# Two-layer attention model on one core: last stage in token halves, experts as forty half units, shared first, fold at the second layer's start

### What is the reference?

```python
x = x + xattn0(layernorm(x), ctx, mask)      # x: 16 x 56 x 256, ctx: 16 x 1500 x 128
x = x + (layernorm(x) @ factors summed) / sqrt(8) + bias
x = x + xattn1(layernorm(x), ctx)            # 16 heads, rmsnorm on q and k
xt = layernorm(x).reshape(896, 256)
probs = softmax(xt @ w_router)               # 16 experts
top_w, top_i = top_k(probs, 4); top_w /= sum(top_w)
g = silu(einsum('td,edh->teh', xt, we1)) * einsum('td,edh->teh', xt, we3)
moe = einsum('teh,ehd->td', g * cw[:, :, None], we2)   # cw: top_w at top_i, else 0
shared = silu(xt @ ws1) * (xt @ ws3) @ ws2             # hidden 512 = four units of 128
x = x + shared / 5 + moe * 4 / 5
```

### What was edited?

The loads of the first context batch and of Wv and Wo of the second layer are issued in the stage between the layers. The fold is done at the start of the second attention, and y of the first eight batches at its end. The last stage takes tokens in two halves, experts as forty units of one expert and half the tokens; the four shared ones come first and add up in PSUM. Six weight buffers and five of hidden parts take the place of two. The four largest of 16 are found by `max` and `match_replace`. The loops of the experts are written out; the store is in four parts. The tables of the change, the opening of the second layer and its end, the loads, and the order of each engine in the last stage; `keep_fold(i)` copies fold bank i to `m.vo`, `values_out`, `tokens_high`, `tokens_low`, `gate`, `hidden`, `hidden_high` and `hidden_low` are the copies, splits and products of before, for one half.

```diff
-        land = sb("land", [C, S], F32)
+        land = m.land
...
-            load_land(0)
-            load_nat(0, 0)
             load_land(1)
...
             high_parts(0, 0)
-            act.wait_ge(s.ctx_lo, 1)
-            high_parts(1, 1)
-            for t in range(LAG):
-                exp(0, 0, t)
+            for i in (0, 2, 4):
+                keep_fold(i)
+            exp(0, 0, 0)
+            keep_fold(6)
+            exp(0, 0, 1)
             batches(act, body)
+            act.wait_ge(s.ctx_lo, B)
+            for i in range(KC):
+                act.wait_ge(s.y_pe, i + 1)
+                act.activation(land[:, HALF * i:HALF * i + HALF], slots[:, 0, i, 0:HALF], ACT.Copy).then_inc(s.y_act, 1)
...
-                    if t == 0 and nxt:
+                    if t == (6 if b == 0 else 0) and nxt:
...
+            def fold(i):
+                if i >= 4:
+                    before = i - 4 if i < 6 else i - 2
+                    pe.wait_ge((s.fold_act, s.fold_dve)[before % 2], before // 2 + 1)
+                for c in range(2):
+                    last = pe.matmul(fold_bank(i)[:, D * c:D * c + D], m.wvT1[:, 2 * i + c, :], m.vo[:, 2 * i + c, :], start=True, stop=True)
+                last.then_inc(s.fold_pe, 1)
+            def values_fold(i, heads):
+                for h in heads:
+                    last = pe.matmul(slots[:, 0, i, 0:HALF], m.vo[:, h, 128 * i:128 * i + 128], m.qs[:, 0:8, h, :], start=h == 0, stop=h == H - 1)
+                return last
+            for i in range(5):
+                fold(i)
             for t in range(LAG):
                 for half in range(2):
                     scores_half(0, 0, t, half)
+            for i in range(5, 8):
+                fold(i)
             batches(pe, body)
+            pe.wait_ge(s.scaled, NT * B)
+            pe.wait_ge(s.o_done, B)
+            values_fold(0, range(0, 4))
             sums(B - 1)
+            values_fold(0, range(4, H)).then_inc(s.y_pe, 1)
+            values_fold(1, range(H)).then_inc(s.y_pe, 1)
...
+            sp.dma_start(m.land[:, :], a.ctxT[:, 0, :]).then_inc(s.ld_next, 16)
+            sp.dma_start(m.nat0[:, :, :], a.ctxN[0, :, :, :]).then_inc(s.ld_next, 16)
+            sp.dma_start(m.wvT1[:, :, :], a.wvT1).then_inc(s.ld_next, 16)
+            sp.wait_ge(s.ready, RING.index(("y", 1, 1)) + 1)
+            sp.dma_start(m.vo[:, :, :], a.wo1).then_inc(s.ld_next, 16)
+            sp.wait_ge(s.ld_next, 64)
...
+SHARED, NW, NWE, NHID, NPART = 4, 6, 3, 3, 5
+UNITS = [(e, half) for half in range(2) for e in range(SHARED)] + [(e, half) for e in range(SHARED, NEXP) for half in range(2)]
+NU = len(UNITS)
+GROUPS = [(range(0, SHARED), 0), (range(SHARED, 2 * SHARED), 1)] + [(range(u, u + 1), UNITS[u][1]) for u in range(2 * SHARED, NU)]
+SEQ = [("o", 0), ("o", 1), ("y", 0), ("t", 0), ("t", 1), ("y", 1), ("W", 0), ("o", 2), ("o", 3), ("W", 1), ("W", 2), ("W", 3)]
+SEQ += [("t", 2), ("t", 3), ("Y", 0), ("route", 0), ("W", 4), ("W", 5), ("W", 6), ("W", 7), ("W", 8), ("Y", 1)]
+for u in range(2 * SHARED + 1, NU):
+    SEQ += [("W", u), ("Y", u - 7)]
+SEQ += [("Y", len(GROUPS) - 1)]
...
-            sp.dma_start(wvT[:, :, :], a.wvT1).then_inc(s.ld_wv, 16)
-            sp.dma_start(wo[:, :, :], a.wo1).then_inc(s.ld_wo, 16)
...
+            for e in range(NEXP):
+                if e >= NWE:
+                    sp.wait_ge(s.w_lo, e - NWE + 1)
+                row = (e + E) % NEXP
+                sp.dma_start(we[e % NWE][:, :], a.experts[row, :, :]).then_inc(s.ld_e, 16)
+                if e + 1 < NEXP:
+                    sp.wait_ge(s.ld_e, 16 * (e + 1))
+            for half in range(2):
+                for i in range(2):
+                    sp.wait_ge(s.add, 4 * (len(GROUPS) - 2 + half) + 2 * i + 2)
+                    tiles = slice(4 * half + 2 * i, 4 * half + 2 * i + 2)
+                    sp.dma_start(out[:, tiles, :], m.x[:, tiles, :]).then_inc(s.st_out, 16)
...
+            layer_norm_half_scalar(act, m, s, 0)
+            weights_high(0)
+            weights_high(1)
+            values_out(0)
+            tokens_high(0)
+            weights_high(2)
+            weights_high(3)
+            values_out(1)
+            gate(0)
+            hidden_high(0)
+            gate(1)
+            layer_norm_half_scalar(act, m, s, 1)
+            hidden_high(1)
+            gate(2)
+            hidden_high(2)
+            gate(3)
+            hidden_high(3)
+            tokens_high(1)
             act.wait_ge(s.logit, 2)
+            act.wait_ge(s.pad, 1)
+            act.activation(ex[:, :, 0:E], lsub[:, :, :], ACT.Exp).then_inc(s.exp, 1)
+            for u in range(4, NU):
+                gate(u)
+                hidden_high(u)
+                for e in range(4, NEXP):
+                    if u == (e if e < NW else max(2 * e - 6, e + 2)):
+                        weights_high(e)
...
+            def add_rows(g, i):
+                units, half = GROUPS[g]
+                e = UNITS[units[0]][0]
+                need(dve, s.add, added_before(g))
+                dve.wait_ge(s.y, 2 * g + i + 1)
+                for j in range(2 * i, 2 * i + 2):
+                    weight = 1.0 / (TOPK + 1.0) if e < SHARED else cw[:, 4 * half + j, e - SHARED:e - SHARED + 1]
+                    row = m.x[:, 4 * half + j, :]
+                    dve.scalar_tensor_tensor(row, bank_out(half, j), weight, row, ALU.mult, ALU.add).then_inc(s.add, 1)
...
+            def keep_best():
+                dve.wait_ge(s.exp, 1)
                 for j in range(NTT):
+                    dve.max(best[:, j, :], ex[:, j, :]).then_inc(s.best, 1)
+                dve.wait_ge(s.best, NTT)
+                dve.memset(best[:, :, TOPK:8], -1.0).then_inc(s.best, 1)
...
+            def drop_best():
+                dve.wait_ge(s.best, NTT + 1)
+                for j in range(NTT):
+                    dve.match_replace(rest[:, j, :], best[:, j, :], ex[:, j, :], 0.0).then_inc(s.rest, 1)
+            def weights():
+                dve.wait_ge(s.rest, NTT)
+                dve.tensor_tensor(sel[:, :, :], ex[:, :, 0:E], rest[:, :, 0:E], ALU.subtract).then_inc(s.rt, 1)
...
+            rows_in(0)
+            norm_sums(0)
+            norm_rows(0)
+            rows_in(1)
+            hidden(0)
+            norm_sums(1)
+            hidden_low(0)
+            hidden(1)
+            norm_rows(1)
+            hidden_low(1)
+            for u in range(2, SHARED):
+                hidden(u)
+                hidden_low(u)
+            add_rows(0, 0)
+            add_rows(0, 1)
+            logits()
+            for u in range(SHARED, NU):
+                hidden(u)
+                if u > 2 * SHARED:
+                    add_rows(u - 7, 0)
+                hidden_low(u)
+                if u > 2 * SHARED:
+                    add_rows(u - 7, 1)
+                if u == 5:
+                    keep_best()
+                if u == 6:
+                    drop_best()
+                if u == 7:
+                    weights()
+                    dve.wait_ge(s.cw, 1)
+                if u == 8:
+                    add_rows(1, 0)
+                    add_rows(1, 1)
+            for i in range(2):
+                add_rows(len(GROUPS) - 1, i)
...
+            def gates(u):
+                e, half = UNITS[u]
+                pe.wait_ge(s.w_lo, e + 1)
+                pe.wait_ge(s.x_lo, half + 1)
+                hi, lo = whi[e % NW], wlo[e % NW]
...
+            def rows_out(g):
+                units, half = GROUPS[g]
+                pe.wait_ge(s.t_act, 2 * half + 2)
+                if g == 1:
+                    pe.wait_ge(s.logit, 2)
+                need(pe, s.add, added_before(g))
+                for j in range(4):
+                    tokens = slice(TT * j, TT * j + TT)
+                    y = bank_out(half, j)
+                    for u in units:
+                        e = UNITS[u][0]
+                        if j == 0:
+                            pe.wait_ge(s.h_lo, u + 1)
+                        hi, lo = whi[e % NW][:, 512:512 + D], wlo[e % NW][:, 512:512 + D]
+                        pe.matmul(y, hlo[u % NPART][:, tokens], hi, start=u == units[0], stop=False)
+                        pe.matmul(y, hhi[u % NPART][:, tokens], lo, start=False, stop=False)
+                        last = pe.matmul(y, hhi[u % NPART][:, tokens], hi, start=False, stop=u == units[-1])
+                    if j % 2 == 1:
+                        last.then_inc(s.y, 1)
...
```

More of the change, by code:

```diff
@@ L785, in body @@
                 for t in range(NT):
+                    if b == 0 and t == 3:
+                        high_parts(1, 1)
                     if t == NT - LAG and nxt2:
@@ L865, in body, with keep_fold @@
                         normalise(b - 1)
-                    if nxt and t == 6:
+                    if nxt and t == (7 if b == 0 else 6):
                         query_low(b + 1, 1 - par)
+            def keep_fold(i):
+                dve.wait_ge(s.fold_pe, i + 1)
```

(213 more changed lines are left out.)

133 lines of the change are left out of this document (38 added, 95 removed).

### What did one profiled run look like?

How to read it: one execution, slowest core, us unless ns; L and a number is a source line. 1 busy time by engine, 2 the same in 40 slices (tenths; PEclk the granted TensorE clock), 3 DMA queues, 4 the chain that set the end, 5 groups by cost and what they waited for, 6 DMA issues and landing times. The chain is left out here.

```text
span 2282.9 us, 27314 instructions
## 1 busy us (share of the span) xinstructions
PE 2162.5 (95%) x8834; PEld 1563.0 (68%) x8834; DVE 1585.0 (69%) x2587; ACT 944.3 (41%) x2525; POOL 1354.7 (59%) x1055
## 2 busy tenths in 40 slices
PE   7899999999999999999999998799999999886998
PEld 5477777777777777777776555566666666544887
DVE  2498888988889888898875326466666666505666
ACT  2244454444444444444544143444444434312332
POOL 0187777877778777787775000677877877602221
PEclk9799999999999999999999999999999999987999
DMA  2100000000000000000011000211111111010111
GB/s 85 54 14 28 28 14 28 14 28 28 15 27 14 28 28 16 26 14 28 24 38 56 39 0 1 88 35 55 47 35 54 46 36 41 1 71 14 49 41 37
DMA packets 14437, 75.61 MB, mean 33 GB/s; under 512 B 1666, under 2 KB 2146, under 8 KB 13058
## 3 DMA queue, kind: packets, MB, share of 16 engines
q1 hardware_dynamic: 14306, 74.00, 9.8%
HBM read 73.08 MB, written 0.92 MB: 32 GB/s over the span
## 5 line engine op out<-in xcount | busy, mean ns | idle before, releaser
L476 POOL TENSOR_TENSOR l_prod<-l_prod 125x256 f32<-125x256 f32 x576 | 416.9, 737 | 283.4 <-DVE l_prod L544 282.3
L544 DVE TENSOR_TENSOR l_prod<-l_side,l_xq 125x512 f32<-125x512 f32 x576 | 394.5, 685 | 55.0 <-PE l_side L679 47.1
L814 POOL TENSOR_TENSOR l_acc<-l_acc,l_probs 125x896 f32<-125x896 f32 x160 | 345.4, 2159 | 82.5 <-ACT l_probs L776 67.0
L678 PE MATMUL l_side<-norm_lo,l_chi 128*125 128x512 f32 x768 | 387.0, 504 | 0.0
L415 ACT ACTIVATE l_probs<-l_slots,mask_bias 125x448 f32<-125x448 f32 x384 | 238.2, 632 | 353.0 <-PE l_slots L618 352.9
L834 DVE TENSOR_TENSOR l_scaled<-l_slots,rk 125x896 f32<-125x896 f32 x192 | 207.0, 1084 | 202.9 <-PE l_slots L890 200.0
L470 POOL TENSOR_TENSOR l_acc<-l_acc,l_probs 125x896 f32<-125x896 f32 x160 | 338.4, 2115 | 0.0
L397 ACT ACTIVATE l_prod_act<-l_prod_act 125x128 f32<-125x128 f32 x768 | 228.0, 298 | 235.5 <-DVE l_prod_act L544 235.5
L901 PE MATMUL l_psO<-l_probs,l_nat 125*128 125x448 f32 x768 | 319.8, 538 | 2.7 <-ACT l_probs L776 2.7
L776 ACT ACTIVATE l_probs<-l_scaled 125x896 f32<-125x896 f32 x192 | 182.7, 952 | 319.2 <-DVE l_scaled L834 295.5
L679 PE MATMUL l_side<-norm_hi,l_chi 128*125 128x512 f32 x768 | 302.8, 394 | 0.0
(11 more groups left out here) (191 smaller groups left out, 3870.9 us busy)
## 6 DMA issues: line engine op xcount, KB each, us to landing
l_nat<-in_ctxN SPq DMA_DIRECT2D x24, 750.0 KB
land<-in_ctxT SPq DMA_DIRECT2D x16, 750.0 KB, 4.1
l_land<-in_ctxT SPq DMA_DIRECT2D x16, 750.0 KB, 10.5
post_we<-in_experts SPq DMA_DIRECT2D x20, 384.0 KB, 3.0
spare<-in_ctxN SPq DMA_DIRECT2D x8, 750.0 KB
pre_wqT<-in_wqT SPq DMA_DIRECT2D x1, 2048.0 KB, 8.0
spare<-in_wo SPq DMA_DIRECT2D x1, 2048.0 KB, 7.8
mid_fac<-in_factors SPq DMA_DIRECT2D x1, 2048.0 KB, 9.1
```

Of the source, the lines that this page charges most:

```text
L476: pool.tensor_tensor(buf[:, :, 0:C // 2], buf[:, :, 0:C // 2], buf[:, :, C // 2:C], ALU.add).then_inc(s.half_sum, 1)
L544: dve.tensor_tensor(to[:, :, :], bank, xt.unsqueeze(1).to_broadcast([KT, 4, C]), ALU.mult).then_inc(s.side_dve, 1)
L678: pe.matmul(bank[0:KT, :], chi[b % 2][:, keys], m.norm_lo[:, cols], start=True, stop=False)
L814: pool.tensor_tensor(acc[:, :], acc[:, :], P[t % NP][:, :], ALU.add).then_inc(s.acc, 1)
```

### What were the times without the change?

| what | value |
| --- | --- |
| time, median of 3 runs | 2283.69 us (2280.13 to 2285.53) |
| the profiled execution: its time, its span | 2284.79 us, 2282.9 us |
| PE, DVE, POOL, ACT busy | 95%, 69%, 59%, 41% |
| last 40th parts of the span, PE busy in tenths | 9 9 8 8 6 9 9 8 |
| PE waits on a load in the last stage | 16.9 us, once |
| window 2107 to 2283 us: PE, DVE busy | 155.55 us, 114.30 us of 176 |

### Faster or slower?

The kernel now needs 3.4% less time.

The kernel takes 2204.74 us (2202.88 to 2205.92, 4 runs) against 2282.39 us: ratio 0.9658, 95% interval 0.9641 to 0.9675. That is 77.7 us less. The span of the profiled execution fell by 80.0 us, from 2282.9 to 2202.9. TensorE's busy time fell by 15.7 of them (2162.5 us before, 2146.8 after); the other 64.3 were its waits. Part of the 15.7 are products that ran at the lower granted clock before: the 32 of the fold took 9.7 us and take 7.9 now, the router's 32 took 6.1 and take 3.8, the 16 transposes in front of them 3.2 and 1.9.

A forecast was written before the change was run, and what follows sets the result against it. TensorE was taken to set the end: followed from 1988.6 us, its products end near 2203; plus 10 us for small waits and 7 for the last half unit and store, less 4, gave 2216 us, range 2202 to 2240.

The forecast's parts named there:

- Loads and fold: Second layer's start: the 9.75 us fold and its loads fit where TensorE stands, between 1425.0 and 1444.4 us.
- 4 us for the earlier start: Second attention: with the context preloaded, the value products start about 4 us earlier, an estimate.
- Opening in halves: Last stage's opening: first half's sums, normalisation and splits lie under y's second half, top four under the shared experts.
- Half units: Experts in the last stage: 480 gate products take 97.4 us and 480 row products 56.2 us on TensorE.
- VectorE keeps up: Experts' half units: VectorE needs 3.2 us against TensorE's 3.84, so it should keep up.
- The feared other way: Routed half units: 2.55 us of VectorE work stands open before each of 32, giving 2298 us; chance of slower 0.03.
- its 4 us taken off: Sum's last term: 4 us subtracted, the size estimated for the value products' earlier start with the context preloaded.
- The second half of y with its transposes: Last stage's opening: begins near 2016 us and ends, with four transposes, near 2043.
- small waits: Added to TensorE's path: 10 us for waits at the switches of halves and tables.
- the last half unit and the store: Kernel's end: 7 us added to TensorE's path for these two.
- the 17 us added on top: Added to TensorE's path: 10 us for small waits and 7 us for the last half unit and the store.

### Why was the prediction right, and which of its terms were off?

The kernel got 77.7 us faster, 2282.4 to 2204.7 us, because three stretches in which TensorE stood still were filled with products that were ready: with the loads, the fold and the first half of y moved, and nothing else, the kernel before took 31.0 us less, and with the opening of the last stage, and with the order of the experts' products, put back alone, the kernel after took 20.0 and 18.9 us more. The prediction followed TensorE's products end to end and gave 2216 us, range 2202 to 2240. The mechanism held; the sum was 11 us too high, and the result lies near the low end of the range.

- **Loads and fold.** The forecast was that the fold fits in at the second layer's start, where TensorE stands, and that the loads' wait goes. The kernel before with this part alone took 31.0 us less (2251.5 us), and its wait on the load, 16.9 us, was gone. The stretch was not as empty as the forecast had it: of 19.4 us TensorE waited 13.6 and ran score products in the rest. The forecast's 4 us for the earlier start were 5.4 (19.4 us to 14.0 between the last query and the first value product). Before, ScalarE waited 7.0 us there for the load of the second context batch, whose split stood ahead of the first exponential, and that split has left this place:

```profile
1439.80 1.46 ACT L764 ACTIVATE l_chi<-l_land 128x1500 fp32r<-128x1500 f32 x1 [7.01 <-DMA l_land<-in_ctxT]
```

- **Opening in halves.** The forecast was that norm, transposes and splits of one half lie under y of the other, and the routing under the shared experts. With the whole opening put back the kernel after took 20.0 us more, with 6.2 us of waiting for the norm, 9.4 us for the low weights, and slow products between: the router's took 6.2 us in place of 3.6.
- **Half units.** The forecast counted 480 gate products at 0.203 us and 480 row products at 0.117 us without waits, 7.69 us per expert, where before it took 8.78. From 2081.5 to 2189.2 us TensorE was busy for 107.70 of 107.70 us. With only the order of products put back, gates, gates, rows, rows, it took 18.9 us more, with 17 waits of about 1 us for the hidden's low part.
- **VectorE keeps up.** The forecast was 3.2 us of 3.84 per half unit; it was busy 79.04 of 107.70 us in that stretch, 2.82 us per half unit, since pairs of additions overlap (0.88 us for two). The feared other way, in which additions and low part, 2.55 us, stand open before each routed half unit and the kernel takes 2298 us, did not come about: the waits on low parts are 2.1 us in all. A small form of it showed with the order of products put back, where additions ahead of the low part cost some 0.2 us per expert.
- **The terms that missed.** TensorE's path was forecast to end at 2216 us and ended at 2202.9, 13.1 earlier; the time is 1.8 us longer than that span, which the sum left out, so 11.3 remain. About 3.6 of the 13.1 lie in front of the last stage, which began at 2008.4 where the forecast, with its 4 us taken off, had 2012. Three things make them up, within rounding: the 1.4 us above, 1 us less of handing over to the last stage, and 1.5 us by which the stage between the layers ended earlier. The last of these is mostly luck, a scatter between executions: its first query product starts anywhere from 1358.1 to 1359.5 us in the profiles of all seven kernels. The second half of y with its transposes took 25.9 us, not 27. From there to the end of the last product it took 164.7 us where 160, and 10 us for small waits, were forecast. TensorE waited 1.2 us at the first shared sum and 0.95 us at the last half unit, and lost 2.7 us to 15 gate products at 0.37 us behind the router: about 5 us. 7 us were added for the last half unit and the store; from the end of the last product to the end of the span there are 3.9 (2199.0 to 2202.9), where before there were 6.7 (2276.2 to 2282.9). The store in four parts is the likely reason; it was not tried by itself. Without the 17 us added on top, the sum stood at 2199, where the last product did end: partly luck too, as an earlier start and a shorter y made good the small waits.
- **The search** (`max` and `match_replace` in place of the ranks of all pairs) is the smallest part. In the order of before it gives 2.7 us, since the first gates wait for GpSimd's low parts beside it. In the order after it is worth 7.8 us (all pairs put back: 2212.5 us), as VectorE then works on the ranks between the shared half units and one low part comes 5.2 us late.

The four parts, one added and three undone, come to 31.0 + 20.0 + 18.9 + 7.8 = 77.7 us, the measured gain. That they close this well is partly luck. Each carries an uncertainty of some us, the search is worth 2.7 or 7.8 us by the order around it, and the store and the sum of the shared experts in PSUM were not separated; the parts need not add.

### What carries over to other kernels?

Where one engine is over 90% busy, look for the stages in which it is not, and lay its instructions end to end with the durations of the rows: what the sum leaves over is the most there is to gain. Where a producer chain runs over three engines, put one unit of other work between it and its consumer: here that order was worth 18.9 us, and the deeper buffers without it gave nothing. And a long chain in the chain of waits is only worth its length if no parallel one ends just before it: taking 11.5 us out of the ranks of all pairs brought 2.7.

### What did the runs show of the hardware?

**A VectorE instruction with two inputs in SBUF and a GpSimd subtraction ran one after the other.** In the kernel before, VectorE's and GpSimd's timelines around the ranks:

```profile
2092.92 3.62 DVE L1337 TENSOR_TENSOR post_cmp<-post_ex 112x2048 f32<-112x2048 f32 x1
2096.58 3.77 DVE L1339 TENSOR_TENSOR post_cmp<-post_cmp,post_tri 112x2048 f32<-112x2048 f32 x1
...
2089.91 4.49 POOL L1300 TENSOR_TENSOR post_xlo<-post_xnT,post_xhi 128x1792 fp32r<-128x1792 f32 x1 [101.13 <-ACT post_xhi L1273]
2094.36 7.69 POOL L1305 TENSOR_TENSOR post_wlo<-post_we,post_whi 128x768 fp32r<-128x768 f32 x2
```

and VectorE's in the kernel before with the search:

```profile
2088.02 3.49 DVE L1338 TENSOR_TENSOR post_sel<-post_ex,post_rest 112x128 f32<-112x128 f32 x1
```

A comparison of the same size took 2.29 us where it had started ahead of GpSimd (2088.28), and GpSimd's subtraction at 2089.91 then took 4.49 us, where it took 3.96 in the kernel before with the search. The two weight subtractions beside the ranks took 3.84 and 3.88 us, where 1.85 is the median of all twenty. With the search, a difference of 112 x 128 took 3.49 us, where the ranks' own addition of that size takes 0.29; it began at 2088.02 and ended at 2091.51, just behind GpSimd's subtraction that began at 2087.40 and lasted 3.96 us. Reductions beside them kept their 2.29 us. So the ranks had also lengthened the chain beside them: with the search TensorE's wait for the low weights was 8.6 us in place of 11.1, and these 2.5 us are nearly all of the search's 2.7. The Trainium skill, SBUF — State Buffer, section "SBUF: two separate sides", says that the pair of ports that the two share goes, between a VectorE instruction with two SBUF inputs and a GpSimd one that reads SBUF, to whichever starts first, for its whole length, and that the other blocks. By that rule the ends follow on each other in this way, and the trace agrees: the difference ended 0.15 us behind GpSimd's subtraction.

**TensorE's granted clock fell while the router's narrow products ran.** The kernel after by windows (us, busy PE, PEld, DVE, ACT, POOL, granted clock, DMA share, GB/s):

```profile
2046.00:2053.00 7.00, 5.80 (x49) 5.42 (x47) 2.31 (x5) 3.85 (x6) 2.13 (x1) 1.00 0.00 0
2053.00:2057.00 4.00, 4.00 (x34) 3.99 (x33) 1.05 (x3) 0.00 (x0) 0.00 (x0) 0.80 0.00 0
2057.00:2060.00 3.00, 3.00 (x9) 2.64 (x8) 0.29 (x2) 2.14 (x3) 0.00 (x0) 0.50 0.00 0
```

TensorE had waited 1.20 us, until 2048.25, and then run without a pause: row products, and from 2052.9 the router's 32 products of 16 columns. The clock was still 1.00 up to 2055, 0.71 in the next us and 0.50 (1.2 of 2.4 GHz) from 2056, and the gate products behind took 0.37 us in place of 0.20. The Trainium skill, TensorE: Matmul & The Clock Gate, section "What's actually happening", lists the low clock as the idle state. Here the records show TensorE busy for 4.00 of the 4.00 us in which it fell. A wait of nearly that length does not lower the clock by itself: with the order of products put back, one of about 1 us stood in every period of 8.94 us, and the granted clock stayed at 1.00:

```profile
2150.00:2217.00 67.00, 58.80 (x361) 54.00 (x360) 42.32 (x95) 20.11 (x36) 9.25 (x5) 1.00 0.05 14
```

What differs here is the narrow products; whether they do it without the wait ahead of them, no run here shows.
